# Holding GpSimd's gathers back until the rows of the half step before have landed, in a graph network of four layers

## What was changed

In the edge stage and in all later layers but l2 (kind "prelu"), GpSimd issues the first of a half step's four gathers, then waits until all four gathers of the half step before have landed, and only then issues the other three. `wait_apart` is a wait on the semaphore and an increment of another one. The ring and its slots, the gathers, their order and the other engines' programs are the same.

```diff
@@ -900,6 +900,8 @@
                                 ring[:, j % RING, t * FD:(t + 1) * FD], None, p_table,
                                 bass.IndirectOffsetOnAxis(src_i[:, j * TH + t:j * TH + t + 1].bitcast(U32), 0)
                             ).then_inc(gathered[j % RING], 16)
+                            if j and t == 0:
+                                wait_apart(pool, gathered[(j - 1) % RING], 16 * TH * ((j - 1) // RING + 1), passed)
                     pool.wait_ge(filled, fills_before(NB) + 1)
@@ -1427,8 +1429,11 @@
                                     ring[:, j % RL, t, :], None, table,
                                     bass.IndirectOffsetOnAxis(low_src[:, j * TH + t:j * TH + t + 1].bitcast(U32), 0)
                                 ).then_inc(gathered[j % RL], 16)
+                                if j and t == 0 and spaced:
+                                    wait_apart(pool, gathered[(j - 1) % RL], 16 * TH * ((j - 1) // RL + 1), passed)
+
+
+                        spaced = kind != "prelu"
                         ahead = 0 if exact else RL
                         for j in range(ahead):
                             rows_of_step(j)
```

## The program it belongs to

```python
# layer 0, per edge, then per node
h = relu(concat([x[src], edge_attr]) @ W1.T + b1)
agg = segment_sum(h @ W2.T + b2, dst)             # then a GRU cell of agg and x
# layers 1 and 2
norm = dis[src] * dis[dst]
out = segment_sum((x[src]) * norm, dst) @ W + b   # then relu, or prelu
# layer 3, three times, relu after the first two
m = x @ W
out = segment_sum(m[src] * (dinv[src] * w * dinv[dst]), dst) + b
# after each layer
x = layernorm(x + out)
```

## The kernel as it stood

| | before |
|---|---|
| median of 3 runs | 5051.66 us (5039.47 to 5079.09) |
| profiled execution, its own time | 5057.25 us |
| its span in the profile | 5055.4 us |
| TensorE busy | 4011.6 us (79%) |
| VectorE busy | 3033.9 us (60%) |
| GpSimd busy | 2769.0 us (55%) |
| ScalarE busy | 1510.0 us (30%) |
| granted TensorE clock, mean share of full speed | 0.868 |
| queue of GpSimd's gathers, share of 16 DMA engines | 13.2% |

### One profiled run, no edit

One profiled execution on the slowest core, in us unless ns is written; L12 is line 12 of the kernel. 1 busy time (PEld: TensorE's weight loads), 2 busy tenths in 40 slices (PEclk: granted clock), 3 DMA queues, 4 the chain that ended last, 5 costly groups with the idle time before them and its releaser, 6 DMA issues. The chain is left out here.

```text
span 5055.4 us, 82764 instructions
## 1 busy us (share of the span) xinstructions
PE 4011.6 (79%) x30767; PEld 2674.4 (53%) x30767; DVE 3033.9 (60%) x6100; ACT 1510.0 (30%) x3044; POOL 2769.0 (55%) x2366
## 2 busy tenths in 40 slices
PE   5788887888878863278886887789878889887888
PEld 4666777777777753234443443444444455444344
DVE  8789777878778778655552334344435555523455
ACT  2334454555545442100000000222123434302332
POOL 4667566777767500156653664566346656505663
PEclk7778888889878886699998988899989999998999
DMA  4344555666656562399895665777745545536776
GB/s 138 113 125 147 190 188 183 213 203 216 203 175 212 181 214 67 99 317 322 287 317 162 202 201 160 248 272 272 257 163 182 189 155 191 173 111 244 266 265 247
DMA packets 612759, 1019.73 MB, mean 202 GB/s; under 512 B 90372, under 2 KB 417440, under 8 KB 611976
## 3 DMA queue, kind: packets, MB, share of 16 engines
q1 hardware_dynamic: 476556, 774.14, 45.0%
q0 software_dynamic: 90848, 199.74, 13.2%
q10 hardware_dynamic: 44956, 40.55, 2.5%
HBM read 737.40 MB, written 276.75 MB: 201 GB/s over the span
## 5 line engine op out<-in xcount | busy, mean ns | idle before, releaser
L899 POOL DMA_INDIRECT x<-p_table,src_i x832 | 1168.6, 1405 | 599.0 <-DVE x L666 316.6
L1426 POOL DMA_INDIRECT rows_b<-x_table,low_src x552 | 582.1, 1054 | 637.9 <-POOLq L141 297.8
L1426 POOL DMA_INDIRECT rows_a<-h_table,low_src x412 | 442.0, 1073 | 312.0 <-DVE split_l3b L1717 188.8
L1505 PE MATMUL po_l3b<-mat_l3b,rows_b 128*128 128x512 f32 (+1 forms) x1372 | 583.5, 573 | 29.2 <-DMA mat_l3b<-weights_fwd 24.2
L878 ACT CAST st_cnt<-ps_mat 128x512 bf16<-128x512 f32 (+1 forms) x825 | 445.0, 584 | 483.1 <-PE ps_deg L793 259.8
L808 PE MATMUL ps_mat<-rows_a,hot_s 128*128 128x128 bf16 x4851 | 400.1, 240 | 120.5 <-issue 72.5
L1505 PE MATMUL po_l3a<-mat_l3a,rows_a 128*128 128x512 f32 (+1 forms) x882 | 390.3, 589 | 42.5 <-DMA mat_l3a<-weights_fwd 35.0
L1505 PE MATMUL po_l3c<-mat_l3c,rows_a 128*128 128x512 f32 (+1 forms) x882 | 392.9, 593 | 26.6 <-DMA mat_l3c<-weights_fwd 20.5
L808 PEld LDWEIGHTS ps_mat<-rows_a,hot_s 128*128 128x128 bf16 x4851 | 324.8, 109 | 164.2 <-issue 93.0
L1505 PEld LDWEIGHTS po_l3b<-mat_l3b,rows_b 128*128 128x128 f32 x1372 | 249.6, 202 | 255.9 <-issue 229.2
L1426 POOL DMA_INDIRECT rows_a<-x_table,low_src x276 | 283.4, 1027 | 161.7 <-issue 84.5
(11 more groups left out here) (404 smaller groups left out, 7405.0 us busy)
## 6 DMA issues: line engine op xcount, KB each, us to landing
weights_fwd<-st_wt SPq DMA_DIRECT2D x396, 256.0 KB
mat_l<-counts_fwd SPq DMA_DIRECT2D x112, 896.0 KB
mat_l3a<-weights_fwd SPq DMA_DIRECT2D x56, 1792.0 KB
mat_l3c<-weights_fwd SPq DMA_DIRECT2D x56, 1792.0 KB
counts_rev<-st_cnt SPq DMA_DIRECT2D x588, 128.0 KB
rev_l<-counts_rev SPq DMA_DIRECT2D x84, 896.0 KB
mat_l3b<-weights_fwd SPq DMA_DIRECT2D x42, 1792.0 KB
counts_fwd<-st_cnt SPq DMA_DIRECT2D x396, 128.0 KB
```

The source lines that it names most:

```text
L899: pool.indirect_dma_start(ring[:, j % RING, t * FD:(t + 1) * FD], None, p_table, bass.IndirectOffsetOnAxis(src_i[:, j * TH + t:j * TH + t ...
L1426: pool.indirect_dma_start(ring[:, j % RL, t, :], None, table, bass.IndirectOffsetOnAxis(low_src[:, j * TH + t:j * TH + t + 1].bitcast(U32), 0)
L1505: mm = nc.tensor.matmul(po[:, p % 2, k, 0:nb * P].rearrange("p (d c) -> p d c", c=P), rows[:, s, k * P:(k + 1) * P], cols, start=(s == 0 a ...
```

## Timing with the edit

New time over old: 1.0479, so slower.

The kernel takes 5289.6 us against 5041.75 us before, both medians of 10 runs: a ratio of 1.0479, with a 95% interval of 1.0445 to 1.0513. It became 4.8% slower; the forecast was 5070 us.

What follows compares the result with a forecast made beforehand. It took VectorE and TensorE, handing tiles to each other, to bound the edge stage, and TensorE's products the later layers. No change in the edge stage, 15 us in l3b and 5 us in l3a and l3c gave about +20 us: 5070 us, range 5020 to 5125.

Steps and rivals of the forecast that it cites:

- no work is removed: Whole kernel: the change removes no work and adds 513 waits, 207 of them in the edge stage.
- what bounds the last layer before: Later layers: TensorE's products bound the time, and the gathers feed half steps woven between them.
- the price of a wait: At each wait: rows land within about 2.8 us, so the second gather starts 1.0 to 1.3 us later.
- the sum against the slack: l3c: 68 waits of 1.3 us, 88 us, nearly use up 90.2 us of ring waiting; l3a and l3c together cost 5 us.
- TensorE's wait for planes: l3b: 133 us of waits stretch the bursts between 32 long ring waits; this wait of 30.2 us may grow 15 us.
- the edge stage: Edge stage: 207 waits of 1.3 us, 269 us, stay under GpSimd's 316.6 us of ring waiting, so no change.
- spacing the gathers gains nothing: Edge stage: hardly three gathers are in flight anyway, so no relief of the DMA queues is expected.
- The other side in the prediction: l3a and three other layers: spacing returns half of TensorE's matrix-load waits, 70 us, giving 4980 us; faster by over 1%: 0.11.

## Looking back

### Why the prediction was wrong

**The cause of the loss.** In the four later layers with the wait, GpSimd's rate became tied to the landing of its own gathers, and it fell behind the dense products. Its gathers of l3a ran from 3165.7 to 3605.9 us before, 6.4 us for each of the 69 half steps (a half step is four gathers of 128 rows), and from 3163.7 to 3709.1 us after, 7.9 us for each. With the wait in these layers alone the kernel took 5374 us against 5035 us (ratio 1.0711). With the same waits asking for the half step two before, the ratio was 0.9993; with the same rows asked for behind the third gather instead of the first, 0.9991. So the waits as such cost nothing that can be measured, and neither does a run ahead cut to three gathers; a wait costs when too little issue stands ahead of it to cover the landing.

**Right: that no work is removed, and what bounds the last layer before.** Instruction counts are the same in the traces, and before the change TensorE's products held the chain of waits in the last layer (81.9% of a stretch of it).

**Wrong: the price of a wait.** This is the step that failed in the later layers. The prediction read a landing of 2.8 us after the end of a half step's last gather, at one place in l3b, where the DMA engines were busy 49% of the time, and from it a delay of 1.0 to 1.3 us for each wait. After the change GpSimd stood idle 2.8 to 2.9 us at a wait in l3a, l3b and l3c and 3.5 us in l1, where 0.30 us lie between gathers otherwise: a delay of about 2.5 us, and 3.2 us in l1. Two things lie behind this. In l3a after, four half steps in a row landed 4.35, 1.57, 6.0 and 3.5 us after the end of their last gather. And GpSimd started again some 0.74 us after ScalarE did on the same rows, a term that the prediction put at nothing. The Trainium skill, in "DMA: Bandwidth & Descriptors", section "Anatomy of one DMA — SWDGE (gpsimd) path", gives a fixed cost of about 2 us for one DMA from GpSimd, most of it completion. The trace agrees with it as a floor at best: 4.05 us from the start of the last gather at that place in l3b, and 2.81 to 7.28 us, 4.82 in the median, over the 51 landings in the chain of l3c after.

**Wrong with it: the sum against the slack.** The prediction set waits of 88 us against 90 us of waiting for the ring in l3c and gave l3a and l3c 5 us together. The comparison was a fair one, its term too small. In l3a 179.3 us of waiting for rows stand in place of 77.2 us for the ring, a difference of 102.1 us, and the stage grew by 103; in l3c 171.9 in place of 90.2, 82 us, and the stage grew by 91. In l3b the prediction took the 188.8 us of waiting for the ring, in 32 long waits, to be of little use. They were used up: 28.0 us in 6 waits were left, beside 153.2 us of waiting for rows, 8 us less in all. The stage grew by 28 us all the same. GpSimd's gathers there took 470.2 us instead of 442.0, and TensorE's wait for planes (the rows split in three bfloat16 parts) went from 30.2 to 54.9 us, 25 us more where 15 were forecast. Why the gathers took longer is open.

**Missed: l1.** It got no term of its own, yet grew by 99 us. There GpSimd waited 217.1 us for rows, and for ring slots 16.6 us instead of 95.1. Its matrix loads kept the DMA engines busiest of all stages (a share of 0.89 before). That fits the longest waits, but no run shows it as their cause: l3a with 0.74 and l3b with 0.49 had waits of the same length.

**Missed: the clock fell as well.** TensorE's same 1912 matmuls of l3a were busy 471 us instead of 438, at a mean granted clock of 0.88 of full speed instead of 0.93. With the waits for the half step two before it was 441 us at 0.92, so the lower clock came with the gaps. That it lengthened the stages is not shown: GpSimd's added waiting in l3a alone is as long as the stage's growth, and the chain of l3c after hardly touches TensorE's products (0.6%).

**Wrong: the edge stage.** Its forecast was no change, as waits of 269 us would fit in the 316.6 us that GpSimd waited for ring slots already, and as hardly three gathers were in flight anyway, so that the DMA queues would gain nothing. The first part held: GpSimd waited 211.5 us for rows, and 15.9 us instead of 316.6 for the ring. But the stage became faster. With the wait there alone the kernel took 4964 us against 5035 us (ratio 0.9875); of the 97 us between the two traces about 48 to 65 are the wait's, as two kernels with waits in the later layers alone start l1's gathers at 2077 and 2081 us, the one before at 2113. With the wait for the half step two before, the gain was gone (0.9984). The step that failed here is that spacing the gathers gains nothing; whether it gained through the DMA queues is open. In the trace with the gain VectorE stood idle 48.6 us ahead of its one-hot matrices and TensorE 65.3 us ahead of the products with them, without it 130.6 and 107.6 us. Sooner stores would fit, but the waits put down to a store by name are no shorter, and no run here separates stores from gathers that are issued at other moments.

**The other side in the prediction.** Its way to a faster kernel was that spacing would return half of TensorE's waits for large matrix loads, 70 us in all. In the layers that relief is small, 35.0 to 26.4 us in l3a and 20.5 to 14.4 us in l3c.

### What to carry to other kernels

A producer that waits for its own transfer has a new period: what it issues behind the wait, plus landing, plus its restart. Set that against the consumer's pace in each stage (here 7.9 us against 6.4 us in l3a), with the landing read at many places and not at one, and with the restart counted. Slack shown as waiting for a free slot is real, but it is spent at the true price of the wait. With the wait one batch further back, or behind three of the next batch's four gathers, it cost nothing here (ratios 0.9993 and 0.9991); but where the wait had a gain, in the edge stage, the gain went with it (0.9984).

### What the runs showed of the hardware

- The landing of one half step's four gathers, 128 rows each, varied from 1.6 to 6.0 us after the end of the last gather within 40 us of l3a, in a stage where large matrix loads run beside them (DMA share 0.62).
- GpSimd's next gather after a wait on a DMA started some 0.74 us later than ScalarE on the same rows (3410.78 against 3410.04 us).
- A wait that did not bind could not be seen in the time: 0.9 us of waiting for rows in l3a and a ratio of 0.9993 with the waits for the half step two before.
- Holding gathers back in the edge stage made the kernel faster by 1.25%, although GpSimd does nothing less there: its busy time in the stage is 1180.38 us before and 1178.65 us after the whole change.
